# Attention: both node masks of a shared group are written one group ahead

### What does this kernel compute?

```python
att = jnp.einsum('ehd,ehd->eh', q[dst], k[src]) / scale
att = jnp.nan_to_num(jnp.clip(att, -50.0, 50.0), nan=0.0, posinf=50.0, neginf=-50.0)
m = jax.ops.segment_max(att, dst, num_segments=n)
ex = jnp.exp(att - m[dst])
s = jax.ops.segment_sum(ex, dst, num_segments=n)
alpha = ex / (s[dst] + 1e-16)
msg = (v[src] * alpha[:, :, None]).reshape(-1, D)
aggr = jax.ops.segment_sum(msg, dst, num_segments=n)
```

### Which lines change?

The second node mask of the shared group was written at the end of the tile, after the messages of the group two back; now both masks are written at the head of the group ahead of the shared one. TensorE spreads the shared group's q rows before it adds the group two back, and no longer after it. For this VectorE's last round of the inner loop is written out behind the loop, under a branch of its own. The two counts on `exp_ready` each rise by one, together with the semaphore's start value.

```diff
-                if ahead:
-                    spread_mask(p, t, g + 1, 0)
+                for u in range(ahead):
+                    spread_mask(p, t + u, g + 1, u)
...
             def weigh_rest(p, t, at):
 
                 first, last, back, _ = at
-                logits_of(p, t, first + 1, True, True)
-                messages(p, t, first, back, OPENS)
+                tiles = 1 if is_last(t) else 2
                 with vec.If(first + 2 < last):
-                    with vec.Fori(first + 2, last) as g:
-                        logits_of(p, t, g, True, True)
-                        messages(p, t, g - 1, back, INNER)
+                    logits_of(p, t, first + 1, 1, True)
+                    messages(p, t, first, back, OPENS)
+                    with vec.If(first + 3 < last):
+                        with vec.Fori(first + 2, last - 1) as g:
+                            logits_of(p, t, g, 1, True)
+                            messages(p, t, g - 1, back, INNER)
+                    with vec.Else():
+                        pass
+                    logits_of(p, t, last - 1, tiles, True)
+                    messages(p, t, last - 2, back, INNER)
                 with vec.Else():
-                    pass
+                    logits_of(p, t, first + 1, tiles, True)
+                    messages(p, t, first, back, OPENS)
...
                     else:
-                        spread_mask(p, t + 1, last, 1)
                         messages(p, t, last - 1, back, BEFORE_LAST)
...
+                final = isinstance(t, int) and t == TILES - 1
                 with pe.If(first + 2 < last):
                     spread_q(p, t, first + 2, 0)
                 with pe.Else():
-                    pass
+                    spread_q(p, t, last, 0 if final else 1)
...
+                    spread_q(p, t, last, 0 if final else 1)
                     add_group(p, t, last - 2, False, INNER)
                 with pe.Else():
                     pass
-                final = isinstance(t, int) and t == TILES - 1
-                spread_q(p, t, last, 0 if final else 1)
                 add_group(p, t, last - 1, False, BEFORE_LAST)
```

More of the change, by code:

```diff
@@ L806, in logits_of @@
                 if inner:
-                    vec.wait_ge(exp_ready, group_at(p, sweeps, g) - 1)
+                    vec.wait_ge(exp_ready, group_at(p, sweeps, g))
                 vec.tensor_tensor(logits[:, :, :], clip_a[:, :, :], clip_b[:, :, :], ALU.add).then_inc(logits_ready, 1)
@@ L812, in messages @@
                 sum_mask(p, t, g, back, u)
-                vec.wait_ge(exp_ready, group_at(p, sweeps, g))
+                vec.wait_ge(exp_ready, group_at(p, sweeps, g) + 1)
                 k = bass.ds(g & 1, 1)
@@ L819, in messages, with is_last @@
                     weights.unsqueeze(3).broadcast_to([P, GC, H, HD]), ALU.mult).then_inc(msg_ready, 1)
+            def is_last(t):
+                return isinstance(t, int) and t == TILES - 1
             def weigh_rest(p, t, at):
                 first, last, back, _ = at
-                logits_of(p, t, first + 1, True, True)
-                messages(p, t, first, back, OPENS)
+                tiles = 1 if is_last(t) else 2
                 with vec.If(first + 2 < last):
-                    with vec.Fori(first + 2, last) as g:
-                        logits_of(p, t, g, True, True)
-                        messages(p, t, g - 1, back, INNER)
+                    logits_of(p, t, first + 1, 1, True)
[8 more added lines that the diff above has]
+                    messages(p, t, last - 2, back, INNER)
                 with vec.Else():
-                    pass
+                    logits_of(p, t, first + 1, tiles, True)
+                    messages(p, t, first, back, OPENS)
             def tile_of(array, t):
@@ L989, in n @@
                     return counts[k] if k < len(counts) else 0
-                def is_last(t):
-                    return isinstance(t, int) and t == TILES - 1
                 def close(t, at, read_former, node_work):
@@ L997, in close @@
                     if is_last(t):
-                        logits_of(p, t, last, False, True)
+                        logits_of(p, t, last, 0, True)
                         messages(p, t, last - 1, back, BEFORE_LAST)
@@ L1015, in attend_step @@
                         spread_mask(p, 0, at[0][0], 0)
-                    logits_of(p, s * 2, at[0][0], True, False)
+                    logits_of(p, s * 2, at[0][0], 1, False)
                 def own_weights():
@@ L1036, in attend_step @@
                 if n(0) > 1:
-                    logits_of(p, s * 2 + 1, at[1][0], True, False)
+                    logits_of(p, s * 2 + 1, at[1][0], 1, False)
                 if more and n(5):
@@ L1440, in _ @@
             pe.sem_inc(msg_ready, 1)
+            pe.sem_inc(exp_ready, 1)
             pe.sem_inc(mask_ready, 1)
```

### Where does the old version spend its time?

One profiled execution on the slowest core, in us unless ns is written; L12 is line 12 of the kernel. 1 busy time (PEld: TensorE's weight loads), 2 busy tenths in 40 slices (PEclk: granted clock), 3 DMA queues, 4 the chain that ended last, 5 costly groups with the idle time before them and its releaser, 6 DMA issues.

```text
span 6978.3 us, 113242 instructions
## 1 busy us (share of the span) xinstructions
PE 4437.0 (64%) x22557; PEld 3654.0 (52%) x22656; DVE 3754.4 (54%) x10472; ACT 604.5 (9%) x1438; POOL 4690.1 (67%) x4897
## 2 busy tenths in 40 slices
PE   6455665566676566777445566667777766766666
PEld 4345554444554345555334445456666655565665
DVE  7234566223455123455223445677777767777776
ACT  0000000000000000000000001001122220111111
POOL 2777775777774777775577777677655537776552
PEclk9556666788888788888555677898888889888887
DMA  3222221333332333332122222455444325544432
GB/s 79 52 54 57 59 59 54 104 104 109 110 112 76 104 104 105 106 106 79 43 52 55 58 62 60 137 148 151 134 121 115 111 79 148 147 141 125 113 106 60
DMA packets 312599, 662.85 MB, mean 95 GB/s; under 512 B 85145, under 2 KB 134312, under 8 KB 312482
## 3 DMA queue, kind: packets, MB, share of 16 engines
q0 software_dynamic: 200704, 514.10, 26.8%
q1 hardware_dynamic: 64590, 111.62, 5.5%
q10 hardware_dynamic: 47188, 35.73, 1.6%
HBM read 625.40 MB, written 35.72 MB: 95 GB/s over the span
## 4 chain that ended last, share of the span: by engine, by line
POOL 36%; issue 20%; PE 18%; DVE 15%; DVEq 7%; DMA 2%; POOLq 1%; ACT 0%; SPq 0%; ACTq 0%
POOL ring L1201 36%; PE acc_ps L1561 7%; DVEq L366 4%; PE q_ps L1495 3%; PE acc_ps L1505 2%; DMA ring<-rows,idx_stage 2%; DVE wide L795 1%; PE mix_pair_ps L1704 1%; DVE dots L798 1%; PE bank L1455 1%; PE mix_pair_ps L1590 1%; DVE masks L607 1%; DVE msg L816 1%; DVE rows L763 1%; DVE rs_y L415 1%
## 5 line engine op out<-in xcount | busy, mean ns | idle before, releaser
L1201 POOL DMA_INDIRECT ring<-rows,idx_stage x4704 | 4642.8, 987 | 2064.0 <-issue 1675.0
L1561 PE MATMUL acc_ps<-ring,masks 128*128 x7808 | 2006.8, 421 | 1572.9 <-SPq L1117 1028.7
L1561 PEld LDWEIGHTS acc_ps<-ring,masks 128*128 128x128 f32 x7808 | 1594.0, 256 | 1953.1 <-issue 1810.0
L607 DVE SCALAR_TENSOR_TENSOR masks<-dst_f,neg_first,lane 128x256 f32<-128x256 f32 x1952 | 904.8, 484 | 2263.5 <-PE acc_ps L1561 1894.3
L1495 PE MATMUL q_ps<-own,conv_only 128*128 (+1 forms) x3904 | 634.2, 320 | 389.3 <-DVE conv_only L615 388.0
L1505 PE MATMUL acc_ps<-msg,masks 128*128 x3904 | 614.4, 305 | 378.0 <-DVE msg L816 376.6
L1495 PEld LDWEIGHTS q_ps<-own,conv_only 128*128 128x128 f32 x3904 | 577.5, 229 | 427.8 <-issue 421.6
L1505 PEld LDWEIGHTS acc_ps<-msg,masks 128*128 128x128 f32 x3904 | 541.1, 208 | 462.0 <-issue 459.8
L615 DVE TENSOR_SCALAR conv_only<-conv_only,node_id 128x512 f32 x488 | 242.8, 498 | 484.2 <-PE q_ps L1495 169.2
L629 DVE SCALAR_TENSOR_TENSOR masks<-dst_f,neg_first,lane 128x512 f32<-128x512 f32 x488 | 365.5, 749 | 23.0 <-issue 15.3
L798 DVE TENSOR_REDUCE dots<-wide 128x32 f32<-128x512 f32 x392 | 269.0, 686 | 13.4
(11 more groups left out here) (201 smaller groups left out, 3712.2 us busy)
## 6 DMA issues: line engine op xcount, KB each, us to landing
conv_only<-dst_rows SPq DMA_DIRECT2D x394, 256.0 KB, 3.4
ring<-rows,idx_stage POOLq DMA_INDIRECT x4704
rows<-own ACTq DMA_DIRECT2D x48, 256.0 KB
rows<-wide ACTq DMA_DIRECT2D x48, 256.0 KB
rows<-own ACTq DMA_DIRECT2D x26, 128.0 KB
rows<-own ACTq DMA_DIRECT2D x7, 448.0 KB
out<-own ACTq DMA_DIRECT2D x24, 128.0 KB
w_ff<-in_L_gnn_W SPq DMA_DIRECT2D x4, 256.0 KB
```

Source lines behind the costliest of these rows:

```text
L607: return vec.scalar_tensor_tensor(out=to, in0=dst_f[:, bass.ds(col + 2 * h, 2)].unsqueeze(2).broadcast_to([P, 2, P]), scalar=neg_first[:, ...
L1201: pool.indirect_dma_start(ring[:, j, 0:WIDTH[p]], None, tables[p][:, :], bass.IndirectOffsetOnAxis(ap=idx_stage[:, half, j:j + 1], axis=0) ...
L1561: ins = pe.matmul(to, masks[:, u, j, :], rhs, start=False, stop=final and j == GC - 1)
```

### How long did it take before?

| | us |
|---|---|
| median of 3 runs | 6976.87 (6974.33 to 6978.97) |
| the profiled execution, its own time | 6980.21 |
| its span in the profile | 6978.3 |

### What was predicted before the run?

Early tiles of a pass were bound by the gather, later ones by VectorE and its handshakes with TensorE. About 119 us of removable waits, less 25 and 20 us, gave a gain of about 74 us: 6905 us, range 6860 to 6968.

### Faster or slower?

The kernel now needs 0.8% more time.

| | before | after |
|---|---|---|
| median, us | 6977.43 (6973.56 to 6983.32, 8 runs) | 7033.58 (7027.74 to 7040.26, 8 runs) |
| ratio to before | 1 | 1.008 (95% interval 1.0069 to 1.0091) |
| span of the profiled execution, us | 6978.3 | 7029.3 |

A forecast was written before the change was run, and what follows sets the result against it.

The forecast's parts named there:

- VectorE's wait for the spread q rows at the switch from the even to the odd tile vanishes: Switch from even to odd tile: matmuls run while VectorE makes logits and messages; about 119 us of waits removable.
- 25 us are lost again to the gather's pace: Stretches at the pace of the gather: a gain there turns into longer waits for landed rows, 25 us taken off.
- The later adding has slack: TensorE's adding of the group two back: may come later, as the exponentials needing it come a tile later; no size given.
- The extra branch and the written-out round cost 0.2 us in each of 98 tiles, 20 us: VectorE's program in each tile: added branch and written-out round cost perhaps 0.2 us in each of 98 tiles, 20 us.
- The way to the other side: Ahead of VectorE's node mask: bigger branches costing 1.5 us per tile, 147 us against 94, about 7030 us; slower 0.11.

### Why was the prediction wrong?

The changed kernel took 7033.6 us against 6977.4 (ratio 1.008, 1.0069 to 1.0091), where 6905 us was forecast. The main cause: VectorE's code in the loop over pairs of tiles grew from 234 and 231 instructions to 328 and 343, and at each of the 35 jumps back of the loops in the two attention passes VectorE stood idle for 5.6 to 6.8 us instead of about 3.2. That is most of the 109.1 us of additional idle time that the profile calls "issue" (waiting for nothing that it shows) ahead of the node mask, 154.9 to 264.0 us. When only code that never runs was laid in front of both loops, so that they kept their length and began elsewhere, the changed kernel took 6918.9 us (ratio 0.9915 to before, 0.9898 to 0.9931).

- **"VectorE's wait for the spread q rows at the switch from the even to the odd tile vanishes."** Right in kind, smaller in size. The total of these waits fell by 92.0 us, from 169.2 to 77.2; the prediction counted 119 us as removable. At the switch looked at, 2.00 us became none.
- **"25 us are lost again to the gather's pace."** Not seen. The wait for landed rows rose by 6.7 us in the changed kernel, and was 153.1 against 155.6 us once the loops were moved.
- **"The later adding has slack."** Not wholly. VectorE's wait for the sums that it reads out rose from 4.1 to 20.6 us. With TensorE's new order alone, the second mask still written late, this wait was 104.1 us and the kernel took 7047.4 us against 6983.4: the early mask is what keeps the early spreading from costing that.
- **"The extra branch and the written-out round cost 0.2 us in each of 98 tiles, 20 us."** This is the step that failed. The branches cost next to nothing where they stand; what the written-out round costs is paid at another place, at the jump back of the loop around it: 211.6 us of idle time at the 35 jumps, where it was 112.8. Writing the round out with no work moved cost 49 us by itself (7031.9 against 6983.4), and a block of 100 copies that is never executed, inside the old kernel's loop, cost 66 us (7049.4 against 6983.4), both in only one of the two passes.
- **The way to the other side** was named as code size and priced at 7030 us. It was given 11 chances in 100, and put down to 1.5 us per tile at the branches. That the number came so close is partly luck: it set a cost of 147 us against a gain of 94, where the runs show about 110 against 56. The row that should have raised its chance was in the forecast itself: VectorE already stood idle for 3.2 us at "issue" at the head of a pair, and the diff adds about 100 instructions to exactly that loop.

That the idle time is a fetch of code is inferred: the profile calls it "issue", and it does not say which engine the instruction queue q14 serves. The evidence is close, though. The packets on q14 rose from 63 to 249 over the whole changed kernel. Where one pass alone had the long heads, they rose in that pass alone: 92 against 14 with the never-executed block inside the loops, 98 against 17 with the round written out and nothing moved, 97 against 19 with the first loop moved. With both loops moved they fell to 20 and 17, from 98 and 91. And they stand where the time is lost: one or two start inside the idle time of each of the 35 long heads, none in the 35 heads of the kernel before. In "Instruction fetch mechanics" of the page "Runtime: NRT & Kernel Launch", the Trainium skill says that code is prefetched in sequence only, and that a taken branch to a target outside the window held must wait for a fetch. By that rule a jump back to code no longer held must wait; the trace agrees in kind, with 2.8 us more at a head in the mean (6.0 against 3.2) and five packets more for each turn.

Net of the code, the change is a gain as forecast, somewhat smaller: with both loops moved the kernel took 6918.9 us against 6975.3, 56 us less. VectorE's idle time accounts for it nearly: 84 us less waiting for spread q and 9 us less in two smaller waits, against 22 us more for the sums, 11 us more ahead of the logits and 7 us more at "issue", make minus 53 us. With the loop left whole and the second mask under a small branch inside it (246 and 245 instructions), the same order of work took 6933.3 us against 6983.4.

What stays open: which lengths and places of a loop pay. Loops of 336 and 333 instructions in one kernel, at different places, came out one paying and one not, and one of 345 did not pay where one of 343 did; none of 246 or fewer paid. Where the limit lies was not tried. Nor is it known what the 3.2 us are made of that every head has, without packets on q14.

### What carries over to other kernels?

Count what a change adds to the program of an engine inside a loop that turns many times, whether it is executed or not, and look at that loop's jump back and at the packets of the instruction queues before reading anything into the order of the work. If both grow, first make the code shorter, a condition inside the loop instead of a round written out, and only then judge the reordering: here the same reordering measured plus 56 us and minus 56 us, the second time only because the loops began elsewhere. A reordering on one engine can also depend on its partner's half: TensorE's part alone lost 64 us, because it made TensorE wait for a mask that came late.

### What did the runs show of the hardware?

- Code that is never executed and stands outside every loop moved the kernel's time by 115 us (7033.6 to 6918.9 us; the kernel before, measured beside each, took 6977.4 and 6975.3 us), by shifting two loops.
- At a jump back that pays, VectorE stands idle for 5.6 to 7.7 us, where at one that does not it stands for 2.9 to 3.7 us. One attention pass that pays costs 49 to 66 us over 18 or 19 turns.
- Packets on q14 hold 8 KB each (249 packets, 2.04 MB), and a loop that pays takes five of them per turn, one that does not takes none in nearly every turn.
